# Macaron layer on one core: a second bank for the second products, routing's norms cut in pieces, loads and stores in fewer transfers, mixer and routing placed anew

**Trace summary.** How to read it: one execution, slowest core, us unless ns; L and a number is a source line. 1 busy time by engine, 2 the same in 40 slices (tenths; PEclk the granted TensorE clock), 3 DMA queues, 4 the chain that set the end, 5 groups by cost and what they waited for, 6 DMA issues and landing times.

```text
span 504.2 us, 8898 instructions
## 1 busy us (share of the span) xinstructions
PE 371.5 (74%) x2224; PEld 291.8 (58%) x2224; DVE 296.7 (59%) x1114; ACT 187.4 (37%) x418; POOL 223.2 (44%) x232
## 2 busy tenths in 40 slices
PE   1996996988997582898889985999757784268500
PEld 1765775666666582476757774577646783267400
DVE  6766375381688529465699889996996160002011
ACT  1421332336655231464556552555422232033200
POOL 0017327147003715657005767066750767137074
PEclk9989897999999798799999998899976799599955
DMA  8924411425224844239333453734528543666322
GB/s 255 316 71 136 132 31 53 137 58 155 91 84 120 243 121 142 68 93 266 92 105 91 124 145 109 203 107 122 155 88 228 168 135 122 182 165 191 110 79 68
DMA packets 92735, 67.57 MB, mean 134 GB/s; under 512 B 8584, under 2 KB 89104, under 8 KB 92688
## 3 DMA queue, kind: packets, MB, share of 16 engines
q1 hardware_dynamic: 85520, 52.32, 36.3%
q0 software_dynamic: 7168, 14.69, 10.2%
HBM read 43.98 MB, written 23.00 MB: 133 GB/s over the span
## 4 chain that ended last, share of the span: by engine, by line
PE 54%; DVE 19%; issue 10%; POOL 9%; DMA 4%; ACT 3%; POOLq 0%; DVEq 0%; ACTq 0%
PE ps_u L421 13%; PE ps_u L357 13%; PE ps_d L369 10%; POOL xs L896 6%; PE ps_d L452 4%; PE ps_t L347 4%; PE ps_r L390 3%; PE ps_u L441 3%; DVE x_res L742 3%; POOL g L908 3%; DVE x_res L733 2%; DVE xn L649 2%; DVE stats L629 2%; PE ps_t L380 1%; DMA xg<-xs 1%
## 5 line engine op out<-in xcount | busy, mean ns | idle before, releaser
L908 POOL DMA_INDIRECT g<-ys,slot x112 | 112.2, 1002 | 158.2 <-DMA ys<-y 109.9
L896 POOL DMA_INDIRECT xs<-xn,slot x112 | 109.9, 981 | 116.6 <-DVE slot L705 84.6
L357 PE MATMUL ps_u<-xT,w1s 128*128 128x128 f32 x644 | 95.4, 295 | 16.6 <-issue 14.7
L369 PE MATMUL ps_d<-w2s,hT 128*128 x644 | 92.4, 289 | 11.2 <-ACT y L523 10.6
L357 PEld LDWEIGHTS ps_u<-xT,w1s 128*128 128x128 f32 x644 | 87.1, 210 | 20.4 <-issue 18.7
L516 ACT ACTIVATE hT<-ps_u 128x512 f32<-128x512 f32 x84 | 48.7, 579 | 126.8 <-PE ps_d L369 115.8
L369 PEld LDWEIGHTS ps_d<-w2s,hT 128*128 128x128 f32 x644 | 83.6, 201 | 18.0 <-issue 17.7
L742 DVE SCALAR_TENSOR_TENSOR x_res<-g,wk,x_res 128x128 f32<-128x128 f32 x112 | 33.1, 349 | 75.8 <-DMA g<-ys,slot 74.8
L421 PE MATMUL ps_u<-xm,mixT 128*128 128x512 f32 x160 | 76.6, 612 | 0.6 <-ACT xm L500 0.6
L347 PE MATMUL ps_t<-ident,xg 128*128 128x128 f32 x161 | 35.2, 302 | 31.0 <-issue 26.1
L768 DVE SCALAR_TENSOR_TENSOR prod<-th,v_pad 128x1024 f32<-128x1024 f32 x32 | 39.2, 1224 | 20.5 <-ACT th L565 20.1
(11 more groups left out here) (91 smaller groups left out, 307.4 us busy)
## 6 DMA issues: line engine op xcount, KB each, us to landing
w1s<-in_L_ffn_w_dram SPq DMA_DIRECT2D x161, 128.0 KB
ys<-y SPq DMA_DIRECT2D x77, 128.0 KB, 2.3
xg<-xs SPq DMA_DIRECT2D x21, 384.0 KB, 4.4
xs<-zeros SPq DMA_DIRECT2D x10, 256.0 KB, 4.3
xg<-xs SPq DMA_DIRECT2D x7, 320.0 KB, 5.8
x_res<-in_L_attn_x_dram SPq DMA_DIRECT2D x4, 512.0 KB, 4.9
out_dram<-x_res SPq DMA_DIRECT2D x16, 128.0 KB
xs<-xn,slot POOLq DMA_INDIRECT x112
```

Source lines behind the costliest of these rows:

```text
L357: i = pe.matmul(bank[:, c:c + P], w1s[:, G % NW, t, k * P:(k + 1) * P], xT[:, G % 2, t * P:(t + 1) * P], start=True, stop=True)
L369: i = pe.matmul(ps_d[:, t * D:(t + 1) * D], hT[:, G % 2, t, k, :], w2s[:, bass.ds(held[G][t], 1), k * D:(k + 1) * D], start=(k == 0), stop ...
L896: pool.indirect_dma_start(out=xs[n % 2], out_offset=bass.IndirectOffsetOnAxis(ap=slot[:, n % RING, k, j:j + 1], axis=0), in_=xn[:, n % 2, ...
L908: pool.indirect_dma_start(out=g[:, k, j, :], out_offset=None, in_=ys[n % 2], in_offset=bass.IndirectOffsetOnAxis(ap=slot[:, n % RING, k, j ...
```

**Starting point.**

| | us |
|---|---|
| median of 3 runs | 507.04 (504.19 to 508.17) |
| profiled execution, device time | 506.24 |
| its span | 504.2 |
| mean granted TensorE clock | 0.898 of full |

**Computes.**

```
def ffn(x):                                   # router_w 8x128, w1 8x128x256, w2 8x256x128
    logits = tokens @ router_w.T
    topk_vals, topk_idx = top_k(logits, 2)
    weights = softmax(topk_vals)
    h = gelu(einsum('td,edf->etf', tokens, w1))
    out_all = einsum('etf,efd->etd', h, w2)
    return sum(weights * out_all[of the two experts of each token])
def attn(x):                                  # 9 gates, 8 shifts along the sequence
    v = x @ value_W.T
    gates = sigmoid(x @ gate_W.T)             # 9 x 128 features
    out = sum over s of roll(v, -s) * gates[s]
    return layernorm(out) * gamma + beta
x = x + 0.5 * ffn(layernorm(x))
x = x + attn(layernorm(x))
x = x + 0.5 * ffn(layernorm(x))
```

**Change tried.**

- `ps_d` gets two banks and `ps_u` three. `down` and `dense_down` wait for the copy or the sum of two steps before, not one.
- Dense stage: only segments 1 and 2 are routed in it. The norm for segment 2 is cut into three pieces (`norm_mean_var`, `inv_std`, `norm_rows`) behind dense sums 4, 5 and 6; `choose` and `places` of both stand behind other sums.
- Segment 3 is routed in segment 1: its norm on DVE behind `norm2(0)`, `router` at pair (1, 4), `rank` at (1, 6). The others move too: segment 4 to (2, 6) and (2, 11), 5 to (4, 4) and (4, 6), 7 to (6, 1) and (6, 3).
- Mixer: the units of sequence 1 all lie in segment 3, pairs 0 to 8 (before 8 of them stood at the end of segment 2); those of sequence 2 in segment 4, pairs 1 to 7. The turns back follow.
- SP: `load_rows(2)` moves to (1, 7), `load_rows(3)` to (2, 8), `load_rows(4)` to (3, 9). Each `load_rows` issues two transfers instead of four. `y` is stored at odd pairs, two pairs at once.
- DVE: `combine_all(1)` and `norm2(1)` come ahead of `choose(4)`; `combine_all(4)` behind `norm(7)`.

```diff
-    CHUNKS = 4
+    CHUNKS = 2
-    NU, NTB, NY, NTH, NW = 4, 2, 4, 6, 4
+    NU, ND, NTB, NY, NTH, NW = 3, 2, 2, 4, 6, 4
-    ROUTER_IN = {0: 1, 5: 2, 11: 3}
-    RANK_IN = {1: 1, 7: 2, 13: 3}
+    ROUTER_IN = {0: 1, 7: 2}
+    RANK_IN = {2: 1, 10: 2}
...
+    ROUTER_AT = {(1, 4): 3, (2, 6): 4, (4, 4): 5, (5, 2): 6, (6, 1): 7}
+    RANK_AT = {(1, 6): 3, (2, 11): 4, (4, 6): 5, (5, 4): 6, (6, 3): 7}
...
+    UNITS_AT[1] = {(3, 0): 4, (3, 1): 2, (3, 2): 2, (3, 3): 2, (3, 4): 2, (3, 5): 2, (3, 6): 2, (3, 7): 2, (3, 8): 2}
...
-        ps_d = psum("ps_d", [P, 512])
+        ps_d = psum("ps_d", [P, ND, 512])
...
-                sp.wait_ge(s_yread, G + 1)
-                t = tiles_of(G)
-                sp.dma_start(ys_tiles[n % 2][:, 2 * q:2 * q + t, :], y[:, G % NY, 0:t, :]).then_inc(s_ystore[G % NY], 16)
+                sp.wait_ge(s_yread, G + 2)
+                t, r = 2 + tiles_of(G + 1), G % NY // 2
+                sp.dma_start(ys_tiles[n % 2][:, 2 * q:2 * q + t, :], y_tiles[:, 4 * r:4 * r + t, :]).then_inc(s_ystore[r], 16)
...
-                    store_y(pair_of(n, q))
+                    if q % 2:
+                        store_y(pair_of(n, q - 1))
...
-                if G:
-                    pe.wait_ge(s_yread, G)
+                if G >= ND:
+                    pe.wait_ge(s_yread, G - ND + 1)
...
-                if i:
-                    pe.wait_ge(s_dread, i)
-                else:
+                if i >= ND:
+                    pe.wait_ge(s_dread, i - ND + 1)
+                elif i == 0:
                     pe.wait_ge(s_w, 16 * FH)
...
-                if i == 0:
+                if i == 1:
                     choose(1)
-                if i == 1:
+                if i == 2:
                     places(1)
-                if i == 3:
-                    norm(2)
+                if i == 4:
+                    norm_mean_var(2)
+                if i == 5:
+                    inv_std(0, LN_EPS)
                 if i == 6:
+                    norm_rows(2)
+                if i == 9:
                     choose(2)
-                if i == 8:
+                if i == 11:
                     places(2)
-                if i == 9:
-                    norm(3)
-                if i == 12:
-                    choose(3)
-                if i == 14:
-                    places(3)
 
             norm2(0)
-            for u in range(1, U):
+            norm(3)
+            gate(0, 1)
+            choose(3)
+            gate(0, 2)
+            gate(0, 3)
+            places(3)
+            for u in range(4, U):
                 gate(0, u)
+
             out_stats(0)
             out_add(0)
-
             norm(4)
+            combine_all(1)
+            norm2(1)
             choose(4)
             places(4)
-            combine_all(1)
-            norm2(1)
```

More of the change, by code:

```diff
@@ L187, in macaron_program @@
         s_down, s_yread = sem("down_done"), sem("y_copied")
-        s_ystore = [sem(f"y_stored_{r}") for r in range(NY)]
+        s_ystore = [sem(f"y_stored_{r}") for r in range(NY // 2)]
         s_xg = [[sem(f"rows_in_{k}_{c}") for c in range(CHUNKS)] for k in range(2)]
@@ L218, in turn_uses @@
                         keys += [("norm2", NORM2_AT[n, q], k) for k in range(2)]
-                    if n in ROUTED and q == ROUTED[n][1]:
-                        keys += [("route", ROUTED[n][0], k) for k in range(2)]
+                    if (n, q) in ROUTER_AT:
+                        keys += [("route", ROUTER_AT[n, q], k) for k in range(2)]
             return {key: i for i, key in enumerate(keys)}
@@ L485, in _ @@
                         turn_norm2(NORM2_AT[n, q])
-                    if n in ROUTED and q == ROUTED[n][1]:
-                        turn_norm(ROUTED[n][0])
-                        router(ROUTED[n][0])
+                    if (n, q) in ROUTER_AT:
+                        turn_norm(ROUTER_AT[n, q])
+                        router(ROUTER_AT[n, q])
                     s, units = units_at(n, q)
@@ L491, in _ @@
                         mix_unit(s, i)
-                    if n in ROUTED and q == ROUTED[n][2]:
-                        rank(ROUTED[n][0])
+                    if (n, q) in RANK_AT:
+                        rank(RANK_AT[n, q])
                 down(pair_of(n, PAIRS - 1))
@@ L606, in _ @@
                         copy_norm2(NORM2_AT[n, q])
-                    if n in ROUTED and q == ROUTED[n][1]:
-                        copy_norm(ROUTED[n][0])
+                    if (n, q) in ROUTER_AT:
+                        copy_norm(ROUTER_AT[n, q])
                     s, units = units_at(n, q)
@@ L611, in _ @@
                         unit(s, i)
-                    if n in ROUTED and q == ROUTED[n][2]:
-                        gap_tanh(ROUTED[n][0])
+                    if (n, q) in RANK_AT:
+                        gap_tanh(RANK_AT[n, q])
                 copy_y(pair_of(n, PAIRS - 1))
@@ L834, in _ @@
             norm(4)
+            combine_all(1)
+            norm2(1)
             choose(4)
             places(4)
-            combine_all(1)
-            norm2(1)
-            gate(1, 1)
-            gate(1, 2)
-            for u in range(3, U):
+            for u in range(1, U):
                 gate(1, u)
@@ L848, in _ @@
             gate(2, 1)
+            norm(5)
             gate(2, 2)
-            norm(5)
             gate(2, 3)
+            choose(5)
             gate(2, 4)
-            choose(5)
-            gate(2, 5)
             places(5)
-            for u in range(6, U):
+            for u in range(5, U):
                 gate(2, u)
@@ L873, in _ @@
                 gate(3, u)
-            combine_all(4)
             out_stats(3)
@@ L878, in _ @@
             norm(7)
+            combine_all(4)
             choose(7)
@@ L900, in gather @@
             def gather(n):
-                for r in range(NY):
+                for r in range(NY // 2):
                     pool.wait_ge(s_ystore[r], 16 * n * (PAIRS // NY))
```

41 lines of the change are left out of this document (23 added, 18 removed).

**Estimate beforehand.** The prediction saw no engine busy throughout, but a chain of waits (PE 54%, DVE 19%, POOL 9%) changing by stage. Span 504.2 - 23.8 - 9.4 = 471.0, plus 2.04 around it, gave 473 us; range 461 to 486 (8 in 10).

**Outcome.** The edit saved 3.8% of the run time.

| | us |
|---|---|
| median of 4 runs after | 486.78 (483.66 to 487.83) |
| median of 4 runs before, same time | 506.52 (504.19 to 508.17) |
| ratio | 0.962, 95% interval 0.955 to 0.969 |
| profiled execution after: time, span | 483.66, 481.9 |
| forecast | 473.0 (461 to 486) |

The change saves 20 us where 33 were forecast, and the median lies just above the range. The profiled span is 10.9 above the forecast sum of 471.0.

The account below looks back on a forecast made before the run.

Parts of the forecast that it names:

- Term 1: Dense stage: PE no longer stops for DVE's sums, and the stage ends at 86.3, 18.3 us earlier.
- Term 2: Segment 1, now with segment 3's routing: segment 3's ranks are done 34.8 us after the dense stage, at 121.1.
- Term 3: Relay through scatter 3, gather 1 and `norm2(1)`: 57.1 us to segment 4's ranks at 178.2; segment 3 starts at 179.
- Term 4: From there to the end of `norm2(2)`: POOL's path and that of PE and DVE meet; 233.7, 23.8 us earlier.
- Term 5: DVE's stretch from `norm2(2)` to scatter 6: same work, 96.3 us, waits for ranks stay, shift of 24 kept.
- Term 6: Kernel's end: fewer SP issues and stores, scatter 7 and last products without waits; 9.4 us less, bounds 5 and 12.
- Late relay: Segment 3's ranks or the gathers slip, and every us passes to the end; with 10 us, 483; chance 0.14.
- Slower: POOL's scatter and gather transfers lose time to DVE; 0.56 us longer each would cancel the gain; chance 0.03.

Follow-up runs that it names:

- norm_whole: The changed kernel with the norm for segment 2 in one piece behind dense sum 4, two banks kept: 484.93 us, 0.962 to the kernel before.
- rows4_choose4: The changed kernel with segment 4's rows loaded at pair (3, 5) and its choice ahead of the last quarter of segment 1's sums: 476.66 us.
- rows4_early: The changed kernel with the load of segment 4's rows moved from pair (3, 9) to (3, 5): 479.87 us, 0.948 to the kernel before.
- rows4_again: The load of segment 4's rows at pair (3, 5) once more, beside the changed kernel: 480.27 us against 485.88.
- all_three: The changed kernel with segment 4's rows and choice earlier, rows 6 loaded behind segment 5's last store, segment 4's sums before segment 7's norm: 472.32 us, 0.937.
- loads_in_4: The changed kernel with a segment's rows loaded in four transfers again: 482.11 us, 0.953 to the kernel before.

**Why the forecast was wrong.**

That the median lies only 0.8 above the range says little for or against the sum: the same kernel gave medians of 480.97 and 485.88 in two later sets of runs, inside it, with the same waits. By all 19 executions (485.6) the forecast is 12.6 short. In the profile of after the 10.9 divide into 1.4 for the dense stage, 6.0 from there to M, 1.0 from M to S and 2.5 for the end.

**Term 1 was right in kind, and right in size within the start's spread**: no stop for a sum, an end of 85.0 to 88.3 for 86.3. Its reason, that the norm had to be cut so that no piece between two sums is longer than a step, was not needed: with the second bank a whole norm costs a stop of 0.38 (norm_whole). And bank and new orders each give most of the gain alone (91.19 and 90.56, of 104.56).

**Term 2 was right**: the ranks of segment 3 were done at 122.2, for 121.1; the dense stage ended 1.4 late.

**Term 3 was 2.3 short.** Counted from D, scatter 4 starts at 96.9 for 94.6. The pieces: the last sums come 22.75 behind gather 1's first transfer (146.41), for 22; the ranks behind PE's stop of 7.10 take 1.2 to reach DVE, not 0.5 (the granted clock is 0.50 from 180.50 to 184.00); row numbers for segment 3 and its scatter take 0.5 more each (125.41 to 146.41 is 21.0, for 20.5). Scatter 3 and gather 1 each have one transfer that DVE held (1.75 at 126.67 and 2.09 at 150.20, for 0.96; see the rivals). That the relay has no slack was right, as rows4_choose4 showed.

**Term 4 is the step that failed.** It let two paths meet, POOL's and PE's with DVE, and said "Segments 2 to 5 load long before use". For segment 4 this is false: the change moves its load to (3, 9), SP gets there when PE is nearly through segment 3, and the rows are a third path. They hold PE for 4.47, PE then runs at a granted clock of 0.50, and as 1.5 MB in flight beside gather 2's last transfers the rows come with the late landing of gather 2's. From scatter 4 to M it took 56.5 for 52.8, of which 0.7 is scatter 4 itself (184.60 to 205.83, 21.2 for 20.5). The prediction's own sign of being wrong, "if PE waits ... for rows or `w1`, in segments 1 to 5", is what came. Moving this one number gave 5.6 of the 13 that were missing in time, and about 4 in the profiles.

**Term 5** held where the rows were in time: 96.8 to 97.0 for 96.3 in rows4_early, rows4_again, rows4_choose4 and all_three. In the changed kernel it is 96.3 to 101.2, since PE, late, holds DVE before ranks; the forecast had said that these waits stay.

**Term 6 was some 3 too good**: E - S 142.6 to 146.0 for 141.1. `w1` loads and a store for two pairs take 5.1 to 5.5 for 4.9; from the load of rows 7 to the end of the last `w1` issue the profile of after has 33.0 for 31.6 (35.3 less 3.7). The products behind gain 2.5 for 2.6, and gather 5 and scatter 7 together 2.6 for 3.1. The larger loads land later: "nothing in the sum, up to 2" can't be told from loads_in_4. The Trainium skill (DMA: Bandwidth & Descriptors, Anatomy of one DMA), whose fit is for transfers from GpSimd's path and not for SP's, would give, as an estimate, 3.8 for 768 KB; the profile after has a median of 5.1 for the first transfer of a load and 7.1 for the 704 KB queued behind it.

**The rivals.** *Late relay* was partly what happened, with another cause than it named. *Slower* had its mechanism right and its size wrong: POOL does lose time to DVE. The mean of a scatter's transfer hides it, 989 ns for 981 before:

```profile
L910 POOL DMA_INDIRECT xs<-xn,slot x112 | 110.8, 989 | 153.6 <-DVE slot L718 121.3
```

The loss is in single transfers, shown in the last section. Scatter 3, gather 1, scatter 4 and gather 2 of after, with DVE's long passes beside them, take 20.69, 21.09, 20.92 and 20.76 from first start to last end; scatter 7 and gather 7, with none, take 19.95 and 19.65. That is 4.3 for the four, where the rival needed 36, and the sum's 20.5 and 22 had room for about half of it. The prediction held the first transfer of scatter 6, 1.00, against this rival; in that same trace the second took 1.50 (at 355.04), beside a gate. The rule of the Trainium skill (GPSIMD Engine Reference, Specifications), that GpSimd and VectorE share SBUF interfaces and contend when a VectorE instruction has two SBUF inputs, agrees with these rows.

**What to carry to other kernels.**

Where a relay has no slack, follow every queue that the change moves a step past, the one that only issues loads above all: a load that used to be far ahead becomes a path of its own when its place in the list is tied to the pace of the stage before. A large transfer that is issued as a gather ends should be looked at twice, since it holds both its own consumer and the gather's. A second output bank and a new order can be two ways to the same gain: each alone brought the dense stage's end from 104.56 to about 91, and in time the bank alone saved 14, the orders alone 11, both together 19 to 25. So try the parts alone, and both of them, before crediting one. A mean over many transfers can hide a few that are held for twice their time: look at the longest ones and at what runs beside them.

**What the runs showed of the hardware.**

*VectorE passes hold indirect transfers.* In the 17 profiles 164 of POOL's 3808 indirect transfers took 1.25 us or more, for some 0.95 usually. Each of the 164 ends 0.81 to 0.86 after the end of a DVE instruction over 128x1024 elements with two inputs in SBUF (a gate's two passes, or the sum with `beta_b`), which takes 1.2 and began between 0.81 before the transfer's start and 0.11 after it. POOL and DVE of after:

```profile
126.67 1.75 POOL L910 DMA_INDIRECT xs<-xn,slot  x1 [0.30 <-issue]
```

```profile
126.37 1.23 DVE L781 SCALAR_TENSOR_TENSOR prod<-th,v_pad 128x1024 f32<-128x1024 f32 x1
```

The pass ends at 127.60, the transfer at 128.42. The next eleven transfers of scatter 3 start 0.09 to 0.12 before the end of a pass and are not held, so that a scatter or gather loses about 1 us and not 1 us for each transfer. Scatters 1, 2 and 7 and gathers 5 to 7 have no such pass beside them and no such transfer, in any profile; the kernel before has both too (2.06 at 160.51). This is read from the profiles; no run was made to take the passes away.

*Row loads and the end of a gather.* Between the end of a gather's last transfer and the first sum on its rows lie 1.5 to 1.6 with nothing beside it (gather 7). In the five profiles of the changed kernel it is 4.5 to 6.5 for gather 2, with 1.5 MB of row loads issued 0.8 to 3.4 before that transfer's end, and DVE idle for it each time.

*The clock.* Behind stops of PE of 3.83 to 4.47 the granted clock was 0.50 to 0.60 over the next 4 us, behind stops of 1.18 to 1.23 at the same place 1.00.
